# Cross attention with transposed scores and one bank per score group, and a new order of the steps on every engine

## The chip, the cores and the metric

The kernel runs on the 8 cores of one Trainium2 chip. Each core computes 2 of the 16 sequences of the batch by itself, and the cores exchange nothing. The metric is the device time of the slowest core in microseconds.

## The reference, cut to what matters

Two decoder layers on `x` of 16 sequences x 128 tokens x 256 features, each block followed by a residual add and a layer norm (without weights). `ctx` is 16 x 128 x 128, `pos` 16 x 128 x 2.

```python
def cross(x, ctx, pos, Wq, Wkv, Wout, bout):            # 32 heads of 8
    q = (x @ Wq).reshape(b, n, 32, 8)
    k, v = split(ctx @ Wkv, 2)                          # each reshaped to heads
    q, k = apply_axial_rope(q, pos), apply_axial_rope(k, pos)
    w = softmax(einsum('bqhd,bkhd->bhqk', q, k) / sqrt(8))
    return einsum('bhqk,bkhd->bqhd', w, v).reshape(b, n, 256) @ Wout + bout

x = ln(x + self_attention(x))    # 16 heads of 16, biases, causal
x = ln(x + cross(x, ctx, pos, L0 weights))
x = ln(x + lora_ffn(x))          # 256 -> 1024 -> 256 with gelu, top 2 of 8 rank-8 adapters
x = ln(x + latent_attention(x))  # 16 heads, low-rank q and kv, causal
x = ln(x + cross(x, ctx, pos, L1 weights))
x = ln(x + bit_ffn(x))           # activations rounded to 8 bits, weights to -1, 0, 1
```

All in float32. The head sizes are small: a cross head has 8 features, a self head 16.

## The kernel before

The program has six phases (self, cross0, lora, latent, cross1, bit), each for the sequences s = 0 and 1 of the core. A phase of a sequence is cut into named steps, and each of the engines TensorE, ScalarE, VectorE and GpSimd has a function for its part of a step, with waits on semaphores that count the parts done. What sets the order is a table (SCHEDULE, L86): one line per phase and sequence, `<` and `>` for the sequence before and after in the row of twelve units. All four engines walk the same table, and each runs the steps for which it has a function; an engine works strictly in this order.

Attention goes by groups of 4 heads (HG), a group being one bank of 128 x 512 scores: 4 groups per sequence in self and latent, 8 in cross. One group takes these steps:
- S (TensorE): scores. Self and cross multiply the transposed q rows (`qkT`) with a block-diagonal copy of the keys (`kdiag`, made by GpSimd in kT, L1359), 64 rows of the array at a time, so that the two groups of a pair stand in the two halves of the array. Causal phases first add a mask by a product with the identity (L546).
- R, M (VectorE): maximum of each row and head, then `shifted` = scores - maximum, read from the bank.
- X (ScalarE): exponential of `shifted` into `probs`.
- PT (TensorE, ScalarE): four transposes of `probs` into two banks, two copies to `probsT`.
- PV: values times `probsT`, 32 columns of the array per head, with a column of ones for the sums. In self and cross the result is transposed: ScalarE copies it (`ov_sb`) and PO transposes it back.
- PO or, in latent, PV (VectorE): reciprocal of the sums, multiply into `o_sb`.

Then oT, y (transposes of `o_sb`, product with the output weights), z (residual add), stats, var, xn (layer norm, its power on GpSimd). The eight banks: two for scores, two for transposed probabilities, two for values, `front` (bank 6) for q, k, v and transposes ahead of the scores, `back` (bank 7) for y and the prep steps. The front steps of cross are kx (k product, rotation on VectorE, sum on GpSimd), kT, v, xT, q, qT, each reading `front` empty before the next may fill it. The prep steps multiply latent's weights together while cross0 runs. SyncE issues all loads in one queue, most at the start; two groups of them wait for prep steps (L402, L405).

## Time and profile before

| | us |
|---|---|
| time, median of 3 runs | 258.09 (257.82 to 263.32) |
| time of the profiled execution | 257.71 |
| its span on core 6, the slowest | 255.6 |
| spans of the 8 cores | 251.2 to 255.6 |
| TensorE, VectorE, ScalarE, GpSimd busy | 215.6, 174.2, 120.5, 68.4 |

The profile shows one execution on one core. "Busy" of TensorE counts from the start of a product to its modelled end, so it is not a measure of its rate; "PEld" are the loads of its stationary operand. A row of the timeline has start, duration, engine, line of the program, operation and tiles; an idle time before it stands in brackets with what ended it. PEclk is the granted clock of TensorE, 1.00 for the higher of its two levels, 2.4 GHz, 0.5 for the lower, 1.2 GHz.

The last z add of a block (sequence 1) starts at 51.02 us in self, 100.71 in cross0, 231.87 in cross1; in latent the one of sequence 0 starts at 173.42. The table by stretches below is cut there.

### The profile page before, as it was taken

Reading aid. Unit: us, or ns where it says so; the run is one execution under the profiler, and the core shown is the slowest. Engines: PE = TensorE matmul, PEld = TensorE weight load, DVE = VectorE, ACT = ScalarE, POOL = GpSimd, SP = SyncE. Lnnn points to the kernel's source line nnn. Section 1 sums busy time; section 2 is a strip of 40 time slices with the busy share of each in tenths; the row PEclk is TensorE's granted clock in tenths of the full one; section 3 lists DMA queues with packets and bytes.
Section 4 is the critical chain, followed back from the end, with each engine's and each line's share of the span. In section 5 each row is a group of like instructions: output and inputs, shape, how many; then the busy total and the mean of one; then the engine's idle time right before and its main releaser. Section 6 shows DMA issues by size and latency. Waiting matters only on the chain.

```text
span 255.6 us, 4323 instructions; the slowest of 8 cores (251.2 to 255.6 us)
## 1 busy us (share of the span) xinstructions
PE 215.6 (84%) x1448; PEld 145.3 (57%) x1448; DVE 174.2 (68%) x450; ACT 120.5 (47%) x289; POOL 68.4 (27%) x91
## 2 busy tenths in 40 slices
PE   8489997898999899888898899989898899683662
PEld 8134454465645458767786789878574355351131
DVE  0296465685668862684488665797898857769983
ACT  2045444347665574676323253334345465644450
POOL 3044017216201000501473033465317300012111
PEclk9999997999999999999999999999999979979555
DMA  5689999200040019300000000000005000000001
GB/s 97 185 188 320 329 277 319 95 0 0 3 164 0 4 67 268 162 0 3 0 1 4 0 0 3 0 3 0 0 0 190 0 0 3 0 0 3 1 0 41
DMA packets 9365, 17.43 MB, mean 68 GB/s; under 512 B 4256, under 2 KB 6560, under 8 KB 8320
## 3 DMA queue, kind: packets, MB, share of 16 engines
q1 hardware_dynamic: 9344, 17.16, 22.4%
q8 instruction: 12, 0.20, 0.3%
q14 instruction: 9, 0.07, 0.1%
HBM read 16.89 MB, written 0.26 MB: 67 GB/s over the span
## 4 chain that ended last, share of the span: by engine, by line
PE 53%; DVE 23%; issue 9%; ACT 6%; POOL 5%; DMA 3%; SPq 0%; POOLq 0%; DVEq 0%; ACTq 0%
PE bank L555 10%; PE bank L564 7%; PE bank L588 6%; DVE row_max L1058 3%; PE bank L728 3%; PE bank L520 3%; PE bank L524 3%; DVE shifted L1066 3%; DMA w_self<-in_self_qkv 3%; PE bank L633 2%; PE bank L693 2%; POOL kdiag L1359 2%; PE bank L463 2%; DVE xs L1130 2%; PE bank L583 2%
## 5 line engine op out<-in xcount | busy, mean ns | idle before, releaser
L1058 DVE TENSOR_REDUCE row_max<-bank 128x4 f32<-128x512 f32 x48 | 32.8, 684 | 12.0 <-PE bank L555 10.6
L841 ACT ACTIVATE probs<-shifted 128x512 f32<-128x512 f32 x48 | 30.3, 632 | 20.1 <-DVE shifted L1066 19.4
L1066 DVE TENSOR_TENSOR shifted<-bank,row_max 128x512 f32<-128x512 f32 x48 | 33.2, 691 | 4.2
L850 ACT COPY probsT<-bank 128x256 f32<-128x256 f32 x96 | 30.7, 370 | 5.4 <-PE bank L564 5.0
L564 PE MATMUL bank<-ident,probs 128*128 128x128 f32 x192 | 32.5, 294 | 0.0
L555 PE MATMUL bank<-kdiag,qkT 64*128 64x512 f32 x80 | 30.8, 640 | 0.8 <-DVE shifted L1066 0.6
L1374 POOL TENSOR_TENSOR rs<-var,minus_half 128x1 f32<-128x1 f32 x12 | 6.6, 548 | 88.5 <-DVE var L1126 88.5
L564 PEld LDWEIGHTS bank<-ident,probs 128*128 128x128 f32 x192 | 22.1, 148 | 9.1 <-issue 7.1
L858 ACT COPY ov_sb<-bank 128x128 f32<-128x128 f32 x40 | 10.6, 265 | 25.3 <-PE bank L588 24.6
L588 PE MATMUL bank<-probsT,v_cross 128*32 128x128 f32 x256 | 17.0, 300 | 5.9 <-ACT probsT L850 5.1
L1359 POOL TENSOR_TENSOR kdiag<-qkT,cross_mask 128x512 f32<-128x512 f32 x16 | 17.2, 1106 | 3.2 <-ACT qkT L809 3.2
L1101 DVE RECIPROCAL rec<-bank 128x4 f32<-128x4 f32 x48 | 8.5, 176 | 13.7 <-PE bank L595 12.6
L588 PEld LDWEIGHTS bank<-probsT,v_cross 128*32 128x32 f32 x256 | 7.6, 112 | 13.1 <-issue 7.0
L1391 POOL TENSOR_TENSOR kdiag<-kdiag 128x512 f32<-128x512 f32 x8 | 10.6, 1324 | 14.4 <-DVE kdiag L1053 7.3
L555 PEld LDWEIGHTS bank<-kdiag,qkT 64*128 64x128 f32 x80 | 8.6, 184 | 8.1 <-issue 4.6
L1103 DVE TENSOR_TENSOR o_sb<-bank,rec 128x32 f32<-128x32 f32 (+2 forms) x48 | 11.3, 235 | 1.7
L595 PE MATMUL bank<-ident,ov_sb 128*128 128x128 f32 x40 | 12.2, 305 | 0.0
L1345 POOL TENSOR_TENSOR qk<-rot_a,rot_b 128x256 f32<-128x256 f32 x4 | 3.8, 952 | 25.3 <-DVE rot_b L1016 25.3
L595 PEld LDWEIGHTS bank<-ident,ov_sb 128*128 128x128 f32 x40 | 5.9, 148 | 7.6 <-issue 6.1
L1130 DVE TENSOR_SCALAR xs<-z,mv,rs 128x256 f32<-128x256 f32 x12 | 7.0, 586 | 4.6 <-POOL rs L1374 4.6
L520 PE MATMUL bank<-qcT,w_cat 128*128 128x128 f32 x64 | 8.8, 281 | 1.4 <-issue 0.9
L693 PE MATMUL bank<-xT,w_lora_w 128*128 128x128 f32 x64 | 9.8, 275 | 0.0
(206 smaller groups left out, 427.0 us busy)
## 6 DMA issues: line engine op xcount, KB each, us to landing
raw<-in_lat_o SPq DMA_DIRECT2D x1, 2048.0 KB, 19.1
w_lora_w<-in_lora_w SPq DMA_DIRECT2D x1, 1280.0 KB, 21.2
raw<-in_lat_kv SPq DMA_DIRECT2D x1, 1024.0 KB, 9.6
w_lora_w<-in_lat_q SPq DMA_DIRECT2D x1, 1024.0 KB, 12.4
w_lora_w<-in_lora_w SPq DMA_DIRECT2D x1, 1024.0 KB, 5.8
raw<-in_bit_gate SPq DMA_DIRECT2D x1, 1024.0 KB, 6.9
raw<-in_bit_val SPq DMA_DIRECT2D x1, 1024.0 KB, 12.3
raw<-in_bit_out SPq DMA_DIRECT2D x1, 1024.0 KB, 14.3
```

Of the source, the lines that this page charges most:

```text
L520: mm = pe.matmul(front[:, j * T:(j + 1) * T], w_cat[:, HG * g + j, 0:128], qcT[:, s, :], start=True, stop=True)
L555: mm = pe.matmul(sbank[:, :], qkT[rows, s, g * 2 // ph.groups, :], keys.rearrange("p h t -> p (h t)"), start=not ph.causal, stop=True)
L564: mm = pe.transpose(pT_bank[j // 2][:, j % 2 * T:(j % 2 + 1) * T], probs[:, g % 2, j, :], ident[:, :])
L588: mm = pe.matmul(pv_bank[g % 2][OVW * j:OVW * (j + 1), 0:T], v[:, s, h * step:h * step + OVW], probsT[:, g % 2, j, :], start=True, stop=True)
L595: pe.transpose(pv_bank[g % 2][:, T:2 * T], ov_sb[:, g % 2, :], ident[:, :]).then_inc(sem["po_ps"], 1)
L693: pe.matmul(bank[q][:, f * T:(f + 1) * T], w["lora_w1"][:, c, cols], xT[:, s, c, :], start=(f == 0 and c == 0), stop=False, skip_group_che ...
L841: nc.scalar.activation(probs[:, g % 2, :, :], shifted[:, g % 2, :, :], ACT.Exp, scale=float(ph.scale)).then_inc(sem["p_exp"], 1)
L850: nc.scalar.copy(probsT[:, g % 2, 2 * j:2 * j + 2, :].rearrange("p h t -> p (h t)"), pT_bank[j][:, 0:2 * T]).then_inc(sem["pT_sb"], 1)
L1058: V.tensor_reduce(row_max[:, g % 2, :], s_bank[g % 2][:, :].rearrange("p (h t) -> p h t", h=HG), AX_X, ALU.max).then_inc(sem["row_max"], 1)
L1066: V.tensor_tensor(shifted[:, g % 2, :, :], s_bank[g % 2][:, :].rearrange("p (h t) -> p h t", h=HG), bc(row_max[:, g % 2, :], 2, T), ALU.su ...
L1130: V.tensor_scalar(xs[:, (ph.index + 1) % 2, s, :], z[:, s, :], mv[:, s, 0:1], rs[:, s, :], ALU.subtract, ALU.mult).then_inc(sem["xn_ready" ...
L1359: P.tensor_tensor(kdiag[:, s, HG * g:HG * (g + 1), :], bc(qkT[:, s, 2 + chunk, :], 1, HG), bc(mask, 2, T), ALU.mult).then_inc(sem["k_diag" ...
```

## The change

**Cross attention** is computed in another way. Two copies of q and k are kept with gaps between their numbers (`qx`, `kx`, a number at every second place). S_quad multiplies four groups at once, 32 rows of the array each, into banks 0 to 3. VectorE takes only the row maxima, negated, and writes them into the gaps of q (R); in the gaps of k stand ones. E transposes q with its maxima, GpSimd makes a block-diagonal copy of it (`qdiag`), and C multiplies the keys with it: this gives the scores again, transposed and less their maximum. ScalarE takes the exponential straight from the bank into `probsT` (X_cross). PV multiplies values, padded with zeros so that four groups add up in one bank, and then ones for the sums in the same layout; N divides four groups at a time into `oT`. The steps M, PT, PO and oT are gone from cross.

**Self** computes its four groups in one step S with 32-row tiles. **Self and latent** have a bank for each score group, transpose the probabilities back into that same bank, and copy them out in one piece of 128 x 512. The weights of cross1 are loaded into the tiles of cross0 once cross0 is done. **The order** is now a table with a row of steps for each engine by itself (ORDER), where `>` names later units.

TensorE in the last third of cross1, sequence 1. Before, scores (L555), values (L588), transposes of probabilities (L564) and of outputs (L595) alternate:

```order
L555 MATMUL bank0<-kdiag,qkT 128x512
L555 MATMUL bank1<-kdiag,qkT 128x512
L595 MATMUL bank5<-ident,ov_sb 128x128
L588 MATMUL bank4<-probsT,v_cross 32x128 x4
L564 MATMUL bank2<-ident,probs 128x128 x2
L564 MATMUL bank3<-ident,probs 128x128 x2
L595 MATMUL bank4<-ident,ov_sb 128x128
L588 MATMUL bank5<-probsT,v_cross 32x128 x4
```

Now, there:

```order
L591 MATMUL bank0<-kdiag 128x512
L591 MATMUL bank1<-kdiag 128x512
L591 MATMUL bank2<-kdiag 128x512
L591 MATMUL bank3<-kdiag 128x512
L604 MATMUL bank5<-probsT,v_pad 32x128 x4
L607 MATMUL bank5<-probsT,ones_pad 32x128 x4
```

The transposes are gone, the second scores (L591, its operands are views of `kdiag`) fill four banks, and each group has four value and four ones products.

TensorE between self and cross0. Before, the front steps of cross0, sequence 0 (L484, L490, L454, L433, L467) stand among the steps of self, sequence 1:

```order
L555 MATMUL bank1<-kdiag,qkT 128x512
L611 MATMUL bank7<-ident,o_sb 128x128 x2
L484 MATMUL bank6<-w_cross0_kv,ctxT 128x256
L588 MATMUL bank4<-probsT,v_self 32x128 x4
L633 MATMUL bank7<-w_self,oT 128x256 x2
L564 MATMUL bank2<-ident,probs 128x128 x2
L564 MATMUL bank3<-ident,probs 128x128 x2
L490 MATMUL bank6<-ident,qk 128x128 x2
L454 MATMUL bank6<-w_cross0_kv,ctxT 128x256
L433 MATMUL bank6<-ident,xs 128x128 x2
```

Now the same steps follow the two prep steps (L769), which follow the last step of self:

```order
L769 MATMUL bank7<-raw,w_lora_w1 128x64 x16
L530 MATMUL bank6<-w_cross0_kv,ctxT 128x256
L536 MATMUL bank6<-ident,qk 128x128 x2
L544 MATMUL bank6<-ident,qk 128x128 x4
L499 MATMUL bank6<-w_cross0_kv,ctxT 128x256
L478 MATMUL bank6<-ident,xs 128x128 x2
L512 MATMUL bank6<-w_cross0_q,xT 128x256 x2
L520 MATMUL bank6<-ident,rot_a 128x128 x2
L530 MATMUL bank6<-w_cross0_kv,ctxT 128x256
L562 MATMUL bank0<-kdiag,qkT 128x512
```

The keys' gap transpose (L544) is new. On VectorE the first rows were the qk add (L1000) and then sixteen operations on the angles; now the angles come first, and then qk (L1138):

```order
L1101 SCALAR_TENSOR_TENSOR ang<-turns,ang 128x8
L1103 SCALAR_TENSOR_TENSOR ang<-turns,ang 128x8
L1107 TENSOR_SCALAR ang<-ang 128x16
L1138 TENSOR_TENSOR qk<-bank6,w_self 128x512
L1112 COPY cos_x<-turns 128x8
```

The diff, cut to its core:

```diff
-SCHEDULE = [
...
-    "X1 PT0 <PO7 S2 S3 <oT0 R2 M2 PV0 X2 PT1 R3 M3 PO0 <y <stats PV1 X3 PT2 S4 S5 R4 M4 PO1 PV2 X4 PT3 R5 M5 <var "
...
+ORDER = {
+    "PE": [
...
+        "C0 E1 C1 PV0 PV1 PV2 PV3 C2 C3 PV4 PV5 >xqT PV6 PV7 >GV0 >GV1 >GV2 y",
...
-        s_bank, pT_bank, pv_bank = bank[0:2], bank[2:4], bank[4:6]
+        s_bank, pv_bank = bank[0:4], bank[4:6]
...
+        kdc = [kd[s][:, 0:1024].rearrange("p (h t) -> p h t", h=8) for s in range(NB)]
+        qdiag = [kd[s][:, 1024:3072].rearrange("p (c j t) -> p c j t", c=4, j=HG) for s in range(NB)]
+        kTx = [kd[s][:, 3072:3584].rearrange("p (c t) -> p c t", c=4) for s in range(NB)]
+        qTx = [kd[s][:, 3584:4096].rearrange("p (c t) -> p c t", c=4) for s in range(NB)]
...
+            sp.wait_ge(sem["y_ps"], cross0.at("y_ps", NB - 1))
+            sp.wait_ge(sem["xb_ready"], cross0.at("xb_ready", NB - 1))
+            load_weights(4)
...
+                def S_quad(s, i, ph=ph):
+                    before = (ph, s - 1) if s else (phases[ph.index - 1], NB - 1)
+                    if i:
+                        pe.wait_ge(sem["row_max"], ph.at("row_max", s, QG - 1))
+                    elif before[0].kind == "cross":
+                        pe.wait_ge(sem["p_exp"], before[0].at("p_exp", before[1]))
+                    else:
+                        pe.wait_ge(sem["pT_sb"], before[0].at("pT_sb", before[1]))
+                    pe.wait_ge(sem["qkT_sb"], ph.at("qkT_sb", s))
+                    pe.wait_ge(sem["k_diag"], ph.at("k_diag", s, i))
+                    for r in range(QG):
+                        rows = slice(32 * r, 32 * r + 32)
+                        keys = kdc[s][rows, HG * i:HG * i + HG, :]
+                        mm = pe.matmul(bank[r][:, :], qkT[rows, s, i, :], keys.rearrange("p h t -> p (h t)"),
+                                       start=True, stop=True)
+                    mm.then_inc(sem["quad_ps"], 1)
+                def E_step(s, i, ph=ph):
+                    pe.wait_ge(sem["qk_sb"], ph.at("qk_sb", s))
+                    pe.wait_ge(sem["gaps"], ph.at("gaps", s))
+                    pe.wait_ge(sem["row_max"], ph.at("row_max", s, QG * i + QG - 1))
+                    before = (ph, s - 1) if s else (phases[ph.index - 1], NB - 1)
+                    name = "o_T" if before[0].kind == "cross" else "o_norm"
+                    pe.wait_ge(sem[name], before[0].at(name, before[1]))
+                    for c in range(2):
+                        mm = pe.transpose(pv_bank[i][:, (2 + c) * T:(3 + c) * T],
+                                          qx[s][:, 128 * i + 64 * c:128 * i + 64 * c + 64, :].rearrange("p x e -> p (x e)"),
+                                          ident[:, :])
+                    mm.then_inc(sem["mT_ps"], 1)
+                def C_step(s, p, ph=ph):
+                    pe.wait_ge(sem["q_diag"], ph.at("q_diag", s, p))
+                    if p == 0:
+                        pe.wait_ge(sem["kE_sb"], ph.at("kE_sb", s))
+                    if p < 2:
+                        pe.wait_ge(sem["row_max"], ph.at("row_max", s, QG + 2 * p + 1))
+                    else:
+                        pe.wait_ge(sem["p_exp"], ph.at("p_exp", s, 2 * p - 3))
+                    for h in range(2):
+                        rows = slice(64 * h, 64 * h + 64)
+                        mm = pe.matmul(bank[2 * (p % 2) + h][:, :], kTx[s][rows, p, :],
+                                       qdiag[s][rows, p, :, :].rearrange("p j t -> p (j t)"), start=True, stop=True)
+                    mm.then_inc(sem["st_ps"], 1)
+                def PV_cross(s, g, ph=ph):
+                    i, r = g // QG, g % QG
+                    if g == 0:
+                        pe.wait_ge(sem["v_sb"], ph.at("v_sb", s))
+                    pe.wait_ge(sem["p_exp"], ph.at("p_exp", s, g))
+                    o_bank = pv_bank[i]
+                    for j in range(HG):
+                        c0 = PAD + 32 * (16 * i + 4 * j + r) - 8 * r
+                        pe.matmul(o_bank[32 * j:32 * j + 32, 0:T], v_pad[:, s, c0:c0 + 32], probsT[:, g % 2, j, :],
+                                  start=(r == 0), stop=(r == QG - 1), skip_group_check=True)
+                    for j in range(HG):
+                        mm = pe.matmul(o_bank[32 * j:32 * j + 32, T:2 * T], ones_pad[:, PAD - 8 * r:PAD - 8 * r + 32],
+                                       probsT[:, g % 2, j, :], start=False, stop=(r == QG - 1),
+                                       skip_group_check=True)
+                    mm.then_inc(sem["pv_ps"], 1)
...
+                    for r in range(HG):
+                        pe.matmul(s_bank[r][:, :], identb[:, :], causal[:, :, :].rearrange("p h t -> p (h t)"),
+                                  start=True, stop=False)
+                    for c in range(2):
+                        pe.wait_ge(sem["k_diag"], ph.at("k_diag", s, c))
+                        for r in range(HG):
+                            rows = slice(32 * r, 32 * r + 32)
+                            mm = pe.matmul(s_bank[r][:, 2 * T * c:2 * T * (c + 1)], qkT[rows, s, c, :],
+                                           kdiag[rows, s, 2 * c:2 * c + 2, :].rearrange("p h t -> p (h t)"),
+                                           start=False, stop=(c == 1))
+                            if c:
+                                mm.then_inc(sem["s_ps"], 1)
...
+                        mm = pe.transpose(s_bank[g % HG][:, j * T:(j + 1) * T], probs[:, g % 2, j, :], ident[:, :])
+                    mm.then_inc(sem["pT_ps"], 1)
...
+                def X_cross(s, g, ph=ph):
+                    act.wait_ge(sem["st_ps"], ph.at("st_ps", s, g // 2))
+                    act.wait_ge(sem["pv_ps"], ph.at("pv_ps", s, g - 2))
+                    nc.scalar.activation(probsT[:, g % 2, :, :].rearrange("p j t -> p (j t)"), bank[g % 4][:, :],
+                                         ACT.Exp, scale=float(ph.scale)).then_inc(sem["p_exp"], 1)
...
+                def row_max_cross(s, g, ph=ph):
+                    if g == 0:
+                        dve.wait_ge(sem["gaps"], ph.at("gaps", s))
+                    dve.wait_ge(sem["quad_ps"], ph.at("quad_ps", s, g // QG))
+                    V.tensor_reduce(qx[s][:, 32 * g:32 * g + HG, 1], bank[g % QG][:, :].rearrange("p (h t) -> p h t", h=HG),
+                                    AX_X, ALU.max, negate=True).then_inc(sem["row_max"], 1)
+                def N_step(s, i, ph=ph):
+                    dve.wait_ge(sem["pv_ps"], ph.at("pv_ps", s, QG * i + QG - 1))
+                    V.reciprocal(den_rec[:, :], pv_bank[i][:, T:2 * T]).then_inc(sem["den_rec"], 1)
+                    dve.wait_ge(sem["den_rec"], ph.at("den_rec", s, i))
+                    V.tensor_tensor(oT[:, s, i, :], pv_bank[i][:, 0:T], den_rec[:, :], ALU.mult).then_inc(sem["o_T"], 1)
...
+                    pool.wait_ge(sem["kx_ps"], ph.at("kx_ps", s))
+                    P.memset(kx[s][:, :, 1], 1.0).then_inc(sem["gaps"], 1)
+                    P.memset(qx[s][:, :, 1], 0.0).then_inc(sem["gaps"], 1)
                     pool.wait_ge(sem["kx_read"], ph.at("kx_read", s))
-                    P.tensor_tensor(qk[:, s, 2:4, :], rot_a[:, s, 2:4, :], rot_b[:, s, 2:4, :],
+                    P.tensor_tensor(kx[s][:, :, 0], kx[s][:, :, 0], rot_b[:, s, 2:4, :].rearrange("p c d -> p (c d)"),
...
+                def E_step(s, i, ph=ph):
+                    pool.wait_ge(sem["mT_sb"], ph.at("mT_sb", s, i))
+                    for p in (2 * i, 2 * i + 1):
+                        P.tensor_tensor(qdiag[s][:, p, :, :], bc(qTx[s][:, p, :], 1, HG),
+                                        bc(cross_mask[:, HG:2 * HG], 2, T), ALU.mult).then_inc(sem["q_diag"], 1)
```

## Rows read from the trace of the kernel before

**Rows 1.** The page: TensorE's busy time, its share of the span, instructions.
```profile
PE 215.6 (84%) x1448; PEld 145.3 (57%) x1448; DVE 174.2 (68%) x450; ACT 120.5 (47%) x289; POOL 68.4 (27%) x91
```

**Rows 2.** Stretches: length, busy us (instructions) by engine, PEclk, DMA share, GB/s.
```profile
0.00:51.02 51.02, 42.16 (x209) 23.36 (x210) 26.04 (x71) 20.00 (x47) 14.37 (x29) 0.97 0.80 227
51.02:100.71 49.69, 46.08 (x364) 28.46 (x363) 32.85 (x103) 30.57 (x83) 7.88 (x10) 1.00 0.18 54
100.71:173.42 72.71, 65.07 (x475) 56.73 (x474) 52.13 (x114) 30.82 (x62) 27.41 (x32) 1.00 0.06 23
173.42:231.87 58.45, 51.95 (x363) 32.29 (x361) 45.08 (x118) 31.55 (x86) 13.78 (x15) 0.94 0.06 21
231.87:255.60 23.73, 10.30 (x44) 4.50 (x42) 18.09 (x48) 7.53 (x13) 5.00 (x6) 0.58 0.03 11
```

**Rows 3.** Timeline of TensorE, one pair of groups of cross1.
```profile
214.98 1.13 PE L555 MATMUL bank<-kdiag,qkT 64*128 64x512 f32 x4
...
216.03 0.14 PEld L595 LDWEIGHTS bank<-ident,ov_sb 128*128 128x128 f32 x1 [0.76 <-issue]
...
216.29 0.43 PE L588 MATMUL bank<-probsT,v_cross 128*32 128x128 f32 x8
...
216.65 0.66 PE L564 MATMUL bank<-ident,probs 128*128 128x128 f32 x4
...
217.14 0.29 PE L595 MATMUL bank<-ident,ov_sb 128*128 128x128 f32 x1
...
219.80 1.13 PE L555 MATMUL bank<-kdiag,qkT 64*128 64x512 f32 x4
```

**Rows 4.** Groups by shape: busy us, mean ns of one, idle before.
```profile
L1066 DVE TENSOR_TENSOR shifted<-bank,row_max 128x512 f32<-128x512 f32 x48 | 33.2, 691 | 4.2
L1058 DVE TENSOR_REDUCE row_max<-bank 128x4 f32<-128x512 f32 x48 | 32.8, 684 | 12.0 <-PE bank L555 10.6 <-PE bank L550 1.3
...
L850 ACT COPY probsT<-bank 128x256 f32<-128x256 f32 x96 | 30.7, 370 | 5.4 <-PE bank L564 5.0
L841 ACT ACTIVATE probs<-shifted 128x512 f32<-128x512 f32 x48 | 30.3, 632 | 20.1 <-DVE shifted L1066 19.4
...
L1101 DVE RECIPROCAL rec<-bank 128x4 f32<-128x4 f32 x48 | 8.5, 176 | 13.7 <-PE bank L595 12.6 <-PE bank L583 0.9
```

**Rows 5.** Timeline: angles, first maximum, two score steps of self, a mask.
```profile
13.08 1.04 DVE L968 TENSOR_SCALAR ang<-ang 128x8 f32<-128x8 f32 x1
...
17.00 0.68 DVE L1058 TENSOR_REDUCE row_max<-bank 128x4 f32<-128x512 f32 x1
...
21.67 1.12 PE L555 MATMUL bank<-kdiag,qkT 64*128 64x512 f32 x2
...
23.05 1.12 PE L555 MATMUL bank<-kdiag,qkT 64*128 64x512 f32 x2
...
132.56 0.39 PE L546 MATMUL bank<-causal,identb 128*128 128x512 bf16 x1
132.79 1.05 PE L550 MATMUL bank<-kT,kdiag 128*128 128x128 f32 x8
```

**Rows 6.** Groups by shape: the rotation's product and its two halves, the sum.
```profile
L1016 DVE TENSOR_TENSOR rot_b<-bank,sin_x 128x128 f32<-128x128 f32 x16 | 3.8, 280 | 0.0
...
L1345 POOL TENSOR_TENSOR qk<-rot_a,rot_b 128x256 f32<-128x256 f32 x4 | 3.8, 952 | 25.3 <-DVE rot_b L1016 25.3
...
L1010 DVE TENSOR_TENSOR rot_a<-bank,cos_x 128x256 f32<-128x256 f32 x8 | 3.4, 421 | 5.4 <-PE bank L467 3.9 <-PE bank L484 1.5
```

**Rows 7.** Timeline of TensorE: a prep step, a q step of cross.
```profile
53.60 2.00 PE L646 MATMUL bank<-raw,w_lora_w 128*128 128x64 f32 x16
...
197.18 1.13 PE L467 MATMUL bank<-w_cross_q,xT 128*128 128x256 f32 x4 [0.52 <-ACT xT L790]
```

**Rows 8.** Loads: KB, us from issue to landing.
```profile
w_lora_w<-in_lora_w SPq DMA_DIRECT2D x1, 1024.0 KB, 5.8
...
raw<-in_bit_out SPq DMA_DIRECT2D x1, 1024.0 KB, 14.3
```

More of the change, by code:

```diff
@@ L37 @@
 HG = 4
+QG = 4
+PAD = 24
 PVW = 96
@@ L188, in build_decoder @@
                        h_round=2, hq_ready=2, hT_ps=2, hT_sb=2)
-    lora, cross1 = phases[2], phases[4]
+    cross0, lora, latent, cross1 = phases[1], phases[2], phases[3], phases[4]
     FRONT_READ = {"self": ["v_sb"], "cross": ["qkT_sb"], "lora": ["zT_sb"], "latent": ["q_abs", "q_read"],
@@ L473, in qkT_step @@
                     for c in range(4 if ph.kind == "self" else 2):
-                        mm = pe.transpose(front[:, c * T:(c + 1) * T], qk[:, s, c, :], ident[:, :])
+                        rows = qk[:, s, c, :] if ph.kind == "self" else qx[s][:, c * 128:(c + 1) * 128, 0]
+                        mm = pe.transpose(front[:, c * T:(c + 1) * T], rows, ident[:, :])
                     mm.then_inc(sem["qkT_ps"], 1)
@@ L548, in S @@
-                    if ph.kind == "latent":
-                        for j in range(HG):
-                            mm = pe.matmul(sbank[:, j * T:(j + 1) * T], qT[s][:, HG * g + j, :], kT[:, s, :],
-                                           start=False, stop=(j == HG - 1))
-                    else:
-                        rows = slice(g % 2 * 64, g % 2 * 64 + 64)
-                        keys = kdiag[rows, s, HG * (g // 2):HG * (g // 2 + 1), :]
-                        mm = pe.matmul(sbank[:, :], qkT[rows, s, g * 2 // ph.groups, :],
-                                       keys.rearrange("p h t -> p (h t)"), start=not ph.causal, stop=True)
@@ L931, in _ @@
                     "xqT": xqT_step, "gate": gate, "round": round_step, "hT": hT_step}
-            walk(phases, steps)
+            walk(phases, steps, "ACT")
         @block.vector
@@ L1300, in _ @@
                     "wsum": weight_scale, "ternary": ternary}
-            walk(phases, steps)
+            walk(phases, steps, "DVE")
         @block.gpsimd
@@ L1452 @@
 PREPS = 6
+Y_PREPS = (2, 6)
 def chunked(a):
```

231 lines of the change are left out of this document (140 added, 91 removed), and 71 rows, old and new, of tables (ORDER, SCHEDULE).

## The prediction

> **What bounds the kernel now.** I read the share line first [rows 1]: TensorE is busy 84% of the span, no other engine over 68%. Busy TensorE is not TensorE at its rate, so the next view is the table by stretches [rows 2], cut where the last z add of a block ends the block: self 51.0 us, cross0 49.7, lora with latent 72.7, cross1 58.5, bit 23.7. Weight loads tell the stretches apart: in lora with latent they take 56.7 of 72.7 us (TensorE is nearly packed), in the two cross blocks only 28.5 of 49.7 and 32.3 of 58.5. There the timeline of one pair of groups in cross1 [rows 3] shows why. The pair repeats every 4.82 us (214.98 to 219.80), and TensorE has work for about 3.1 of it: scores 1.06 (start to next start), then twice values 0.36 (216.29 to 216.65), probability transposes 0.49 (216.65 to 217.14), output transpose 0.2. The rest is a chain over engines: scores, maximum 0.68, subtraction 0.69, exponential 0.63, transposes, copies of 0.37, values [rows 4]. So cross is bound by a chain, lora with latent by TensorE, bit by a chain again (TensorE 10.3 of 23.7 us).
>
> **The change, part by part.** I walk the new order in program order with durations of these rows, hops of 0.05 us, and add against the span of 255.6; the profiled run took 257.7, 2.1 more, and the median of the runs, 258.1, lies 0.4 above that.
>
> Per cross group it removes the subtraction 0.69, two copies 0.74, a third copy, the four probability transposes 0.49, the output transpose, the reciprocal 0.18 and its multiply [rows 3, 4]. It adds the second scores product (a pair of 64-row tiles, as today, 1.06 for two groups), four ones products, and per four groups two transposes 0.3, a copy 0.38, two diagonals of GpSimd at 1.1 each and one wide reciprocal with multiply. TensorE's own work for four groups goes from 6.2 to: first scores 1.1, second scores 2.1, values and ones 4 x 0.58, transposes 0.5, that is 6.0. So it is no relief for TensorE; VectorE loses about 1.0 per group, ScalarE 1.0.
>
> Three operations have no row. First scores of four groups as four 32-row tiles: one 64-row tile alone took 1.12 and so did two of them [rows 3, 5], so four cost 1.1 if all run together, 2.2 if in twos; I take 1.1, since two tiles cost nothing over one. Values with ones, 16 instructions: eight take 0.36 when fed and 0.43 to their end [rows 3], so 0.45 to 0.72; I take 0.58. Reciprocal of 128x128: 128x4 takes 0.18 and a 128x128 product 0.28 [rows 4, 6], so 0.25 to 0.8; I take 0.4, twice per sequence, once of it on the path.
>
> What bounds cross now is a lock. The first scores of a sequence fill banks 0 to 3, and the second scores go to the same four, so first scores of the next sequence wait for the last exponential of this one. Each sequence has a maximum phase (scores 1.1, four maxima 2.75, scores 1.1, and the diagonals behind the fourth maximum: 8.1 to the second scores) in which TensorE has little, and a product phase (4 x 1.06 + 7 x 0.58 + transposes 0.6 = 8.9) in which VectorE has nothing. They don't overlap: 17.0 per sequence.
>
> Block by block, after against before:
> - Self. VectorE now does the angles ahead of qk. They took 5.3 us, 2.1 of it in steps stretched from 0.17 to 0.58-1.04 while GpSimd made its diagonals [rows 5]; GpSimd is idle there now, so 3.2. The first maximum comes at 19.0 instead of 17.0 [rows 5]. The eight masked scores of both sequences cost 1.38 each before (21.67 to 23.05 [rows 5]), 11.0; fused, 4 x 0.23 for the masks (132.56 to 132.79), two halves of 0.43 and 0.25 of latency, 2.0 per sequence. Then VectorE runs: eight steps and the qk add to 25.5, exponential, transposes and copy to the next scores at 28.2, first maximum 30.2, eight steps to 35.8, tails and both y to 43.1. That is -7.9.
> - Cross0. TensorE's order now has both prep steps (2.0 each with a copy of 0.6 between them [rows 7]) and only then kx; before, kx, kT and v of sequence 0 stood inside self. From kx to the first scores everything goes through one bank: kx 0.6, rotation 1.0 (0.42 + 2 x 0.28), sum 0.95, transposes 0.45, copy 0.4, four wide transposes 0.65, copy 0.6, v with copy 1.0, x with copy 0.8, q 1.1, rotation 1.0, sum 0.95, transposes 0.45, copy 0.4, and hops: 11.1 [rows 4, 6, 7]. So 43.1 + 4.8 + 11.1 = 59.0 for the first scores, then 17.0 and 17.6, then 13.0 for four prep steps, the routing of lora behind the last products, H0, H1 and y. 63.5 against 49.7: +13.8, though H1 (2.7) is moved in from the next block.
> - Lora with latent. The same products, TensorE nearly packed. -2.7 for H1, +1.1 for one score step more, +1.0 for ScalarE, whose weight sums stand ahead of the zT copy and wait for the bit weights: these took 14.3 us to land [rows 8] and are now issued at about 103.7, that is 118. -0.6.
> - Cross1. Its front lies beside latent's work. Last latent y after 17.4, sequence 0 after 17.0 more, sequence 1 after 14.0: 48.4 against 58.5, -10.1.
> - Bit. Sequence 0 is now no further ahead of sequence 1, so VectorE has both: +0.6.
>
> Sum: -7.9 + 13.8 - 0.6 - 10.1 + 0.6 = -4.2, a span of 251.4 and a time of **253.5 us**.
>
> At nothing I cost: the new memsets of GpSimd (under the rotation, 0.6 against 1.0; without that cover 0.6 per sequence in cross0), the move of cross1's weights behind the bit weights (needed 15 us after they are issued), the wait of VectorE on lora's weights ahead of the rotation of q: they are issued at 48.7 and 1 MB took 5.8 [rows 8], so 54.5, against 55.6. That cover is 1 us thick.
>
> Rule against trace. After a 64-row pair the weight load of the next full transpose stood 0.76 us idle [rows 3]; after the column-tiled values the transposes start 0.36 after the values did, before these end at 0.43 [rows 3]. The Trainium skill (TensorEngine Tiling (Array Packing), Key Properties) says that changing the tiling mode drains the engine. The new order changes mode between products and values about 40 times. By that rule, with 0.1 us for each drain that my rows do not hold, the sum would be 4 us worse, inside the forecast's own range below; by the rows it stands, since the 1.06 holds the drain behind a pair and a switch behind values shows none.
>
> **Rivals.**
> 1. Faster, 244: steps in a row flow together. My 1.06 per pair holds 0.2 of latency, which two pairs one behind the other pay once (two instructions of 0.43 are 0.86), and values with ones may take 0.45. 16 pairs x 0.15 + 32 x 0.13 = 6.6, and 8 first scores at 0.9 give 1.6, most on the path, and 1 us more from an uncovered front: -9. For it: in lora, products in a row run without gaps. Against: each product step waits for an exponential or a diagonal.
> 2. Slower, 265: 32-row tiles run in twos. Small tiles issue at the old pace, so first scores of four groups cost 2.2 instead of 1.1, 8 x 1.1 = 8.8, and self's two fused steps 0.9 more each, 1.8; values with ones at 0.62, 32 x 0.04 = 1.3. All of it is on the path: +11.9. It decides from 2.0 us per four groups. For: no row has four tiles. Against: two run as one.
> 3. Late weights, 258: lora's 1 MB lands in 10 us instead of 5.8, VectorE stands before q's rotation, +3.5, with +1 in lora where cross1's weights come behind the bit weights.
> 4. Clock, in the range: TensorE works under half of the time from 47.9 to 66. Where it did so before, the granted clock fell to 0.58 [rows 2]; +3 at most.
> That the parts are not what they say I exclude from the order: the removed steps are gone on each engine.
>
> **Numbers.** The forecast with its own range 249 to 258 has 0.45 (0.15 of it below 252.9), rival 1 0.27, rival 2 0.15, rival 3 0.08, another 0.05. About 2%, 5.2 us, is what a measurement tells here: faster 0.43, within 0.38, slower 0.19. The range, 242 to 265, takes in rivals 1 and 3 and most of 2.
>
> **What would show it.** Right: first maxima of self at 19; first scores of cross0 near 59; about 17 us from one first scores to the next, with VectorE idle in the product phase; last z add of cross0 near 107, of cross1 near 228. Wrong: four first scores over 2 us; a pair of second scores under 0.9; VectorE waiting for a DMA near 50; cross0's last z before 100, which would mean that the front and the prep steps cost less than I gave them.

## The result, and the profile after

The changed kernel took **270.88 us** (median, 268.06 to 271.58), the kernel before 258.87 in the same comparison: ratio 1.046, 95% interval 1.035 to 1.056, slower. The profiled execution took 270.73, its span on the slowest core is 268.9. I had forecast 253.5 and a range of 242 to 265. In some executions, whatever the kernel, the cores of one die show a lower clock and a longer span than the others; the times given for the experiments below are those of executions without this.

The stretches of the changed kernel, cut at the same z adds as [rows 2] (columns as there; PEclk is the granted clock of TensorE):

```profile
0.00:46.91 46.91, 33.95 (x205) 21.46 (x206) 20.13 (x62) 17.66 (x34) 7.75 (x24) 0.82 0.78 227
46.91:116.25 69.34, 56.61 (x494) 32.84 (x495) 25.73 (x72) 21.02 (x43) 19.41 (x25) 0.83 0.06 19
116.25:196.56 80.31, 68.95 (x459) 60.23 (x463) 55.23 (x121) 31.13 (x58) 31.92 (x33) 0.91 0.15 50
196.56:243.32 46.76, 42.23 (x444) 26.08 (x444) 26.64 (x69) 18.46 (x37) 16.80 (x21) 1.00 0.08 27
243.32:268.90 25.58, 10.54 (x44) 4.63 (x42) 19.07 (x49) 7.77 (x13) 4.85 (x6) 0.64 0.03 11
```

| us | self | cross0 | lora, latent | cross1 | bit |
|---|---|---|---|---|---|
| before | 51.0 | 49.7 | 72.7 | 58.5 | 23.7 |
| forecast | 43.1 | 63.5 | 72.1 | 48.4 | 24.3 |
| after | 46.9 | 69.3 | 80.3 | 46.8 | 25.6 |

Where the clock column reads 1.00 (cross1) the block is 1.6 us under the forecast; where it reads 0.82, 0.83 and 0.91 the block is 4 to 8 us over it; in bit, where it reads 0.64 now and 0.58 before, it is 1.3 over. [Rows 2] have 1.00 in the same cross0 and lora. The timeline of TensorE shows what the lower level does. In self, the masks and the fused scores of four 32-row tiles; then cross0's front chain and its first scores, and the same product once more at the full clock:

```profile
17.84 1.91 PE L670 MATMUL bank<-causal,identb 128*128 128x512 bf16 x4
19.68 2.09 PE L676 MATMUL bank<-kdiag,qkT 32*128 32x256 f32 x16
...
54.53 0.51 PE L536 MATMUL bank<-ident,qk 128*128 128x128 f32 x2 [1.92 <-POOL qk L1503]
55.50 0.66 PE L544 MATMUL bank<-ident,qk 128*128 128x128 f32 x4 [0.46 <-ACT qkT L932]
56.83 1.22 PE L499 MATMUL bank<-w_cross_kv,ctxT 128*128 128x256 f32 x2 [0.67 <-ACT kdiag L937]
58.61 0.66 PE L478 MATMUL bank<-ident,xs 128*128 128x128 f32 x2 [0.56 <-ACT v_pad L921]
59.73 2.07 PE L512 MATMUL bank<-w_cross_q,xT 128*128 128x256 f32 x4 [0.46 <-ACT xT L913]
63.72 0.70 PE L520 MATMUL bank<-ident,rot_a 128*128 128x128 f32 x2 [1.92 <-POOL rot_a L1495]
64.88 1.22 PE L530 MATMUL bank<-w_cross_kv,ctxT 128*128 128x256 f32 x2 [0.46 <-ACT qkT L927]
66.03 2.09 PE L562 MATMUL bank<-kdiag,qkT 32*128 32x512 f32 x8
...
86.07 1.14 PE L562 MATMUL bank<-kdiag,qkT 32*128 32x512 f32 x8
```

First scores of four groups take 2.09 at 66.03 and 1.14 at 86.07; the q step takes 2.07 where [rows 7] have 1.13. No pause in this chain is over 1.92 us, but there is one ahead of nearly every step. Its first two steps still ran at the full clock (two transposes 0.51, four 0.66, where later two take 0.70); the clock then fell to 1.2 GHz and stayed there:

```profile
52.00:56.00 4.00, 1.61 (x10) 0.94 (x8) 0.82 (x3) 0.96 (x2) 2.41 (x5) 1.00 0.53 166
56.00:76.00 20.00, 14.75 (x44) 6.64 (x43) 5.80 (x13) 3.78 (x9) 5.95 (x9) 0.50 0.05 20
```

From kx to the first scores the chain took 14.1 us (51.96 to 66.03), where my walk has 11.1.

Two waits are new. ScalarE's weight sums of bit stand ahead of the zT copy and wait for the load:

```profile
127.28 1.91 ACT L1016 ACTIVATE w_self<-raw 128x2048 bf16<-128x2048 f32 x1 [3.80 <-DMA raw<-in_bit_out]
129.10 0.19 ACT L1016 ACTIVATION_READ_ACCUMULATOR w_self<-raw 128x1 f32 x1
129.19 0.35 ACT L1028 COPY zT<-bank 96x256 f32<-96x256 f32 x1
```

The second stands at the start of self. With the angles ahead of the qk add, the add stands behind the load of the positions as well, and TensorE, done with its qk product at 8.8, pauses 5.39 us:

```profile
10.28 0.37 DVE L1092 TENSOR_SCALAR turns<-ang 128x4 f32<-128x4 f32 x2 [10.28 <-DMA ang<-in_pos]
```
```profile
14.18 1.12 PE L520 MATMUL bank<-ident,qk 128*128 128x128 f32 x4 [5.39 <-DVE qk L1138]
```

### The profile page after: what moved, and what is told of

It is laid out like the page before. It is cut to its first block, busy times and chain, and to the rows that moved or that the text cites. A ratio compares the mean times of both kernels' runs of the same rounds, so it can differ in the third digit from the quotient of the medians.

```text
span 268.9 us, 4356 instructions; the slowest of 8 cores (262.3 to 268.9 us)
## 1 busy us (share of the span) xinstructions
PE 212.3 (79%) x1641; PEld 145.2 (54%) x1648; DVE 146.8 (55%) x370; ACT 96.0 (36%) x185; POOL 80.7 (30%) x109
## 4 chain that ended last, share of the span: by engine, by line
PE 52%; DVE 17%; ACT 10%; DMA 8%; issue 8%; POOL 3%; SPq 1%; DVEq 0%; POOLq 0%; ACTq 0%
PE bank L591 6%; DMA raw<-in_bit_out 5%; PE bank L756 5%; PE bank L562 3%; PE bank L639 3%; PE bank L643 3%; PE bank L604 3%; DMA ang<-in_pos 3%; PE bank L686 2%; ACT w_self L1016 2%; PE bank L512 2%; PE bank L607 2%; DVE rot_a L1203 2%; PE bank L660 2%; PE bank L769 1%
## 5 line engine op out<-in xcount | busy, mean ns | idle before, releaser
L1203 DVE TENSOR_REDUCE rot_a<-bank 128x4 f32<-128x512 f32 x32 | 19.9, 682 | 15.4 <-PE bank L562 15.3
L971 ACT ACTIVATE probsT<-bank 128x512 f32<-128x512 f32 x32 | 17.5, 595 | 24.4 <-PE bank L591 18.0
L1510 POOL TENSOR_TENSOR kdiag<-kdiag,cross_mask 128x512 f32<-128x512 f32 x16 | 16.3, 1041 | 23.4 <-ACT kdiag L941 23.4
L591 PE MATMUL bank<-kdiag 64*128 64x512 f32 x64 | 16.8, 628 | 0.9 <-POOL kdiag L1510 0.7
L562 PE MATMUL bank<-kdiag,qkT 32*128 32x512 f32 x64 | 11.7, 809 | 4.3 <-DVE rot_a L1203 4.2
L1196 DVE TENSOR_REDUCE row_max<-bank 128x4 f32<-128x512 f32 x16 | 11.0, 685 | 5.8 <-PE bank L676 4.6
L604 PE MATMUL bank<-probsT,v_pad 128*32 128x128 f32 x256 | 13.4, 281 | 0.8 <-ACT probsT L971 0.7
L979 ACT ACTIVATE probs<-shifted 128x512 f32<-128x512 f32 x16 | 10.1, 631 | 9.3 <-DVE shifted L1218 8.9
L686 PE MATMUL bank<-ident,probs 128*128 128x128 f32 x64 | 11.1, 307 | 1.3 <-ACT probs L979 1.2
L1218 DVE TENSOR_TENSOR shifted<-bank,row_max 128x512 f32<-128x512 f32 x16 | 11.1, 691 | 1.2
L965 ACT COPY kdiag<-bank 64x512 f32<-64x512 f32 x8 | 4.6, 579 | 18.5 <-PE bank L639 18.4
L686 PEld LDWEIGHTS bank<-ident,probs 128*128 128x128 f32 x64 | 8.2, 156 | 4.3 <-ACT probs L979 3.4
```

Of the source, the lines that this page charges most:

```text
L562: mm = pe.matmul(bank[r][:, :], qkT[rows, s, i, :], keys.rearrange("p h t -> p (h t)"), start=True, stop=True)
L591: mm = pe.matmul(bank[2 * (p % 2) + h][:, :], kTx[s][rows, p, :], qdiag[s][rows, p, :, :].rearrange("p j t -> p (j t)"), start=True, stop= ...
L604: pe.matmul(o_bank[32 * j:32 * j + 32, 0:T], v_pad[:, s, c0:c0 + 32], probsT[:, g % 2, j, :], start=(r == 0), stop=(r == QG - 1), skip_gro ...
L686: mm = pe.transpose(s_bank[g % HG][:, j * T:(j + 1) * T], probs[:, g % 2, j, :], ident[:, :])
L971: nc.scalar.activation(probsT[:, g % 2, :, :].rearrange("p j t -> p (j t)"), bank[g % 4][:, :], ACT.Exp, scale=float(ph.scale)).then_inc(s ...
L1203: V.tensor_reduce(qx[s][:, 32 * g:32 * g + HG, 1], bank[g % QG][:, :].rearrange("p (h t) -> p h t", h=HG), AX_X, ALU.max, negate=True).the ...
```

## The experiments

**Theory:** the new order leaves TensorE a pause ahead of each short step of self's start and of cross0's front, the granted clock falls there, and that is the miss. **Rivals:** the DMA wait above; the tail of cross0 with its four prep steps; the serial front itself; a clock that falls for what the new products draw, so that more work would make it worse.

### Cause by cause

**The DMA wait, sums moved behind it** (order of ScalarE, lora's second sequence):

```diff
-xT ru0 wabs0 zT wabs1 spread wabs2 >xT H0 H1 >down D0 D1
+xT ru0 zT spread >xT wabs0 H0 wabs1 H1 wabs2 >down D0 D1
```

> The changed kernel with one thing moved: ScalarE's three weight sums of bit, which wait for the bit weights, stand behind the zT copy, the spread copy and the xT copy of latent, around the hidden steps of lora's second sequence, instead of ahead of them. Theory A (the DMA wait at 127.28 held the zT copy, and with it H0 and down, and this is the larger part of lora's 8.2 us over the forecast): the zT copy comes near 127.5, the first hidden product of sequence 1 near 128 instead of 130.1, the down product near 132 instead of 135.67, and TensorE's pause goes; 3 to 5 us less, about 266 to 268. Rival B (VectorE sets the stretch, the sums only fill ScalarE's idle time): within 1 us of the changed kernel's 270.9.

Measured: 277.92, ratio 1.071 (1.059 to 1.084), 7 us slower than the changed kernel; lora with latent takes 82.4 us on the median core instead of 78.4. The wait itself went, but the 5.7 us of sums now lie between gelu and latent's norm. On a core whose lora began at 114.73:

```profile
126.29 0.37 ACT L1028 COPY zT<-bank 96x256 f32<-96x256 f32 x1 [4.34 <-PE bank L796]
...
130.58 1.91 ACT L1016 ACTIVATE w_self<-raw 128x2048 bf16<-128x2048 f32 x1
132.39 0.19 ACT L1016 ACTIVATION_READ_ACCUMULATOR w_self<-raw 128x1 f32 x1
132.60 1.28 ACT L1039 ACT_TABLE_LOAD   x1
133.89 0.60 ACT L1039 ACTIVATE kdiag<-bank 128x512 f32<-128x512 f32 x1
134.39 1.90 ACT L1016 ACTIVATE w_self<-raw 128x2048 bf16<-128x2048 f32 x1
```

Both theories missed: sums and gelu are one queue, and the time comes back behind them. Counted from the end of cross0, latent's down product (L615) starts 18.1 us behind it instead of 19.4, but the transposes of its normed result (L624) 27.1 instead of 23.8.

**Prep steps moved ahead**, so that the bit weights are issued early:

```diff
-prep0 prep1 kx kT kE v xT q qT >kx S0 >kT
+prep0 prep1 kx prep2 kT kE prep3 v xT q prep4 qT >kx S0 prep5 >kT
...
-prep3 >zT prep4 >H0 prep5 >H1 y
+>zT >H0 >H1 y
```

> The changed kernel with the four later prep steps (1.08 us of TensorE each, copies of 0.59) moved from the tail of cross0 into the pauses of its front chain, behind kx, kE, q and the second kx; the bit weights are therefore issued near 70 instead of 113. Theory A (tail and weights: the preps hold y of sequence 1 and the weights hold ScalarE at 127): cross0's last z add comes 3 to 4 us earlier, near 112, the DMA wait of ScalarE is gone and lora's second sequence starts 3 to 5 us earlier, in all 6 to 9 us less, about 262 to 265. Rival B (the preps fill pauses anyway, and y of sequence 1 waits for the hidden products ahead of it): 2 us less at most from the tail, only the weights' part is left, 266 to 268.

Measured: 270.11 and 272.06, the time of the changed kernel, where both theories had it shorter. But the profiled cores lie between 257.9 and 268.2 us, the one at a clock of 0.906, the other at 0.868: the work got shorter, and the slowest core, which is the time, did not. The wait of ScalarE is gone on every core.

**Dummy products in the pauses of self's start and cross0's front** (13 and 24):

```diff
+def fill(s, k):
+    for _ in range(k):
+        pe.matmul(spot[:, 0:128], ones[:, :], ones[:, :], start=True, stop=True)
```

> The changed kernel with dummy products of 128x128 (nobody reads them) in the pauses of TensorE: 13 around self's first qk transposes and 24 in cross0's front chain, 0.22 us each at full clock. Theory A (the clock fell because TensorE stood between short steps): the masks of self take 0.9 instead of 1.91, the fused scores about 1.1 instead of 2.09, first scores of cross0 1.1 instead of 2.09 twice, q 1.1 instead of 2.07; self ends 2 to 3 us earlier, cross0's block is 3 to 6 us shorter, 262 to 266 in all. Rival B (the lower clock is the chip's power limit and not set by pauses): the steps stay at 2.09, the dummies cost 0.44 each, and the time rises by 3 to 8 us, to 274 to 279.

It took 263.13, a single run, 8 us under the changed kernel, and in the profiled one cross0 takes 63.3 us on the core whose clock stays at 1.00 in it, 68.0 where it is at the lower level for 13.6 us. More work on TensorE made the kernel faster, so it is not the amount of work that lowers the clock. The dummies multiply ones, so this run alone says little of what real products draw; the one pause put into the kernel before, below, does.

**kx, kT, kE and v of cross0's first sequence back inside self** (all four engines; TensorE's order):

```diff
->PT2 >PO0 oT0 >PV1 >PV2 >PO1 >PT3 y
-PO2 PV3 PO3 oT0 y
-prep0 prep1 kx kT kE v xT q
+>PT2 >PO0 oT0 >>kx >PV1 >PV2 >PO1 >PT3 y
+>kT PO2 PV3 PO3 >kE oT0 >v y
+prep0 prep1 xT q
```

> The changed kernel with kx, kT, kE and v of cross0's first sequence moved back into self's second sequence, on all four engines, as the kernel before had it (there without kE). Theory A (the serial chain in front of cross0 is on the path with its whole length): self's end moves out by 0 to 2 us, first scores of cross0 come 6 us after that earlier, near 61 instead of 66, 4 to 6 us less in all, 265 to 267. Rival B (self pays for it, since VectorE and the one front bank are taken there): self ends 3 us or more later and the sum stays within 2 us of 270.9.

Measured 268.27 and 269.92, ratio 1.037 (1.013 to 1.061), 1 to 3 us under the changed kernel. The median core's cross0 ends 2 us earlier, self's end 1.4 later, its cross0 3.8 shorter. The first scores did come near 59 on a core at 255.6, but not sooner, since VectorE then stood for lora's weights ahead of q's rotation, which is my rival 3:

```profile
54.99 0.42 DVE L1149 TENSOR_TENSOR rot_a<-bank,cos_x 128x256 f32<-128x256 f32 x1 [8.09 <-DMA w_lora_w<-in_lora_w]
```

In the changed kernel that wait is absent: the front chain, long as it is, covers the load.

### The clock by itself

**Dummies in every longer pause up to latent**, 114 of them; no other edit:

> The changed kernel with dummy products (128x128, nobody reads them, 0.22 us each at full clock) in every longer pause of TensorE up to latent: some 28 in self's first sequence, 15 at self's end, 30 in cross0's front chain, 9 ahead of the second first scores of its second sequence, 12 and 11 around the q steps of lora and latent. Theory A (pauses of TensorE lower the clock, and the clock is the whole of the miss): the blocks take what the undisturbed cores show, self 42 to 43, cross0 63 to 64, lora 44, latent 47, cross1 29.5, bit 25.6, each core near 252 to 254 in span, lower clock for under 10 us ahead of bit. Rival B (only half of it is the clock): spans stay above 258 at a clock of 0.93 or more.

Measured 258.24 to 261.75, ratio 1.006 (0.998 to 1.013): some 10 us under the changed kernel, and as fast as the kernel before. Core 0, cut as above:

```profile
0.00:41.97 41.97, 38.26 (x294) 29.02 (x297) 20.06 (x61) 17.40 (x34) 7.75 (x24) 1.00 0.87 250
41.97:105.35 63.38, 59.16 (x588) 40.55 (x587) 25.76 (x72) 20.91 (x43) 19.45 (x25) 1.00 0.09 30
105.35:179.09 73.74, 69.13 (x505) 60.87 (x509) 55.36 (x121) 31.22 (x58) 31.87 (x33) 1.00 0.15 48
179.09:226.02 46.93, 42.24 (x444) 26.10 (x444) 26.67 (x69) 18.46 (x37) 16.77 (x21) 1.00 0.08 26
226.02:251.50 25.48, 10.28 (x44) 4.41 (x42) 19.09 (x49) 7.76 (x13) 4.85 (x6) 0.66 0.03 11
```

251.5 us, with cross0 at 63.4 on all eight cores. What is left above that on the other cores (up to 259.2 us) is for the most part the DMA wait, now to be seen alone: cross0 ends at 105 to 106 on all, and where the load lands sets lora and latent. They take 73.7 us on the four cores with landings from 113.8 to 115.1 (core 0 below), 75.0 and 75.2 on two with 117.0 and 117.3, 78.0 with 117.2 and 79.5 with 119.0 (core 5) on the two where TensorE, waiting for ScalarE, also fell to the lower clock for 3.4 us.

```profile
114.13 1.91 ACT L1023 ACTIVATE w_self<-raw 128x2048 bf16<-128x2048 f32 x1 [1.56 <-DMA raw<-in_bit_out]
...
118.96 1.91 ACT L1023 ACTIVATE w_self<-raw 128x2048 bf16<-128x2048 f32 x1 [5.59 <-DMA raw<-in_bit_out]
```

**One pause put into the kernel before** (VectorE does the angles ahead of the first qk add, as the change has it):

> The kernel before with one thing taken from the change: VectorE does the angles ahead of the first qk add, so that TensorE pauses some 5 us longer ahead of the first qk transposes. Theory A (such a pause lowers the granted clock): one or two stretches of the lower level appear between 12 and 22, where the kernel before had none, and self is 3 to 6 us longer than 48.9, more than the 2 to 3 us of the later qk add alone. Rival B (the clock is set by what the change's new products draw): no lower level there, self 2 to 3 us longer.

Measured 264.03 to 264.76, ratio 1.019 (1.009 to 1.028). Stretches of core 1, first of the kernel before, then of this one; and TensorE at the first qk transposes, in the kernel before and behind the longer pause:

```profile
12.00:22.00 10.00, 9.24 (x29) 3.75 (x30) 7.36 (x18) 5.33 (x9) 3.86 (x5) 1.00 0.93 274
```
```profile
12.00:25.00 13.00, 11.73 (x20) 4.84 (x21) 3.48 (x9) 4.89 (x7) 2.71 (x3) 0.50 0.95 300
```
```profile
10.50 0.66 PE L474 MATMUL bank<-ident,qk 128*128 128x128 f32 x4 [0.88 <-DVE qk L1000]
```
```profile
12.13 1.12 PE L474 MATMUL bank<-ident,qk 128*128 128x128 f32 x4 [2.81 <-DVE qk L1000]
13.92 2.07 PE L450 MATMUL bank<-w_self,xT 128*128 128x256 f32 x4 [0.68 <-ACT qkT L804]
```

The pause grew by less than the 5 us that I expected, from 0.88 to between 1.59 and 4.89 over the cores, by where the positions landed. On core 1 the add comes 1.6 us later than in the kernel before, and self ends 5.6 later (55.27 against 49.63); by medians of the cores 3.1 and 6.3 later (55.2 against 48.9), so that the later add is about half of it, and the rest goes with the steps at the lower clock, as at 12.13 and 13.92. The cores bear that out against each other: core 6, whose add stood 1.9 us behind that of core 1 (13.29 against 11.38) but whose clock was low for 3.4 us only, ended self at 53.15. None of the change's products is in this kernel, so they are not what the clock fell for. The angles ahead of qk are the step of my own sum that I had booked as a gain of 2.1 us on the angles and a loss of 2.0 at the first maximum.

**The qk add first again in the changed kernel** (and ScalarE's qkT copy ahead of the sines):

> The changed kernel with VectorE's qk add ahead of the angles again, and ScalarE's qkT copy ahead of the sines. Theory A (the angles ahead of qk make TensorE pause 5.4 us at 8.8 and the clock falls there): no lower level between 12 and 20, masks 0.9, first maximum near 16 to 17, self 2 to 4 us shorter, about 267 to 269 in all, and cross0 keeps its own low stretch. Rival B (the lower level of self comes from a later stretch): self within 1 us of 44.5.

Self 41.4 instead of 44.5 on the median core, but cross0 72.0 instead of 69.4, and 268.41 to 271.35 in all (ratio 1.040, 1.027 to 1.053), the changed kernel's time. What was won in one block was lost in the next, where the clock was low for 17 to 34 us again. Nor did self keep the full clock on every core: on core 7, where TensorE stood 3.09 us for a load ahead of its qk product, it was low for 13.6 us and self took 46.9.

### The other terms

**The wide reciprocal for 32 of 128 columns**, on top of the kernel with dummies, whose blocks repeat:

```diff
-V.reciprocal(den_rec[:, :], pv_bank[i][:, T:2 * T])
+V.reciprocal(den_rec[:, 0:32], pv_bank[i][:, T:T + 32])
```

> The changed kernel with dummies in all pauses up to latent (so that its blocks repeat on every core), and the wide reciprocal of cross done for 32 of 128 columns, the multiply reading these four times: this leaves three quarters of the denominators out. Theory A (the reciprocals lie in VectorE's idle product phase; only the one ahead of the last y of cross1 is on the path): cross0 stays at 63.4 within 0.3, cross1 0.6 to 0.8 less than 29.5 to 30.4. Rival B (one per sequence is on the path, as the prediction had it): 0.65 x 2 less in each cross block, 62.1 and 28.2 to 29.1.

The reciprocal took 0.35 instead of 0.96; cross0 63.2 instead of 63.4 on all cores, cross1 0.5 less, a little under Theory A. So my term was wrong twice and with little effect: the price is 0.96, not 0.4, and in cross0 nearly none of it is on the path.

**Dummies in bit's pauses of the kernel before:**

> The kernel before with dummy products of 128x128 in bit's pauses alone (18, 9 and 12), where its granted clock is at the lower level in 18 to 20 of 23.8 us. Theory A (bit is a chain over VectorE and ScalarE with TensorE's 10 us in it, of which the lower level doubles a part): bit 22 to 23 instead of 23.8, spans 1 to 2 us shorter. Rival B: bit 23.8 as before; the cure is worth something to the changed kernel only, whose pauses are its own.

Bit took 25.6 instead of 23.8, ratio 1.013 (1.011 to 1.016). Both theories missed. The lower level fell from some 20 us of bit to 5 or 6, and bit got longer all the same. The row of 12 did that: on core 0 it runs from 242.78 to 246.5, and the last transposes, whose input VectorE had done at 244.5, start only at 246.37, 18.4 us behind the end of cross1 instead of 15.8. The row of 18 held nothing up: the step behind it waits for VectorE and starts 5.15 us behind that end, as before, and so does the step behind the 9 (11.46), though the products ahead of it were 1.7 us shorter. Up to there VectorE sets bit's pace, and the clock is worth nothing; what it is worth at the end this run doesn't show.

### Putting it together

**Prep steps ahead, dummies in what is left of the pauses, qk add first:**

> The changed kernel with all three cures: the prep steps moved into the pauses of cross0's front chain, dummy products in what is left of TensorE's pauses up to latent, and the qk add ahead of the angles. Theory A (everything from the clock and the tail): self 40 to 42, cross0 58 to 61, lora 44, latent 47, cross1 29.5, bit 25.6, a span of 245 to 249, 4 to 8 us under the kernel before. Rival B (the tail of cross0 was covered): 250 to 253, the same as the kernel before.

It took 255.37 and 256.85, ratio 0.987 (0.972 to 1.002). Lora and latent take 73.7 on all eight cores: with the weights early nothing is left of 75 to 79.5. Cross0 took 65.0, not 58 to 61, since the prep steps had filled the wait for the routing in its tail; without them TensorE stood 3.31 us there and the clock fell for 6.8 us. Core 7:

```profile
40.43:105.43 65.00, 58.93 (x566) 40.07 (x565) 25.76 (x73) 20.83 (x43) 19.48 (x25) 0.95 0.28 74
105.43:179.16 73.73, 69.86 (x510) 60.82 (x509) 55.36 (x121) 31.10 (x58) 31.87 (x33) 1.00 0.05 14
```

**The same with 12 dummies in that tail, y ahead of the hidden products, and dummies in cross1 and bit:**

```diff
->zT >H0 >H1 y
+fs9 fs3 >zT y >H0 >H1
```

> The kernel with all cures (prep steps in cross0's front chain, dummy products, qk add ahead of the angles), and more of the same: 12 dummies ahead of the zT transposes in cross0's tail, y of sequence 1 ahead of the hidden products, 9 ahead of the second first scores of cross1's last sequence, and 18, 2, 8 and 12 in bit's pauses. Theory A (what is left is clock too): cross0 62 to 63.5 instead of 65.2 with its end earlier by the moved y, no lower level in cross0 and cross1, bit 23.5 to 25 instead of 25.6 with less than 10 us at the lower level, spans of 247 to 250, 1 to 2.5% under the kernel before. Rival B (bit is bound by VectorE, its clock does not matter): bit stays at 25.6, spans 250 to 251.

**250.2 us** (249.68 to 250.81), **ratio 0.969, interval 0.967 to 0.971**: it beats both kernels, the one before by 3.1%. The clock reads 1.00 up to the end of cross1 on all cores, and the cores agree within 1 us:

```profile
core 1: 247.5 us, clock 0.995
...
core 5: 246.5 us, clock 0.990
```

Self 40.1, cross0 57.4 (y now earlier, so that more of lora's work lies in the next block, 78.4), cross1 46.9, bit 24.2 on the median core.

**The same without its 155 dummies:**

> The fastest kernel so far (prep steps in cross0's front chain, qk add ahead of the angles, y ahead of the hidden products, dummies in the pauses) without its 155 dummy products, nothing else changed. Theory A (the dummies hold the clock and it is worth most of the gain): spans of 255 to 263 that differ from core to core, lower clock for 40 to 60 us, 3 to 5% slower than with the dummies. Rival B (the new places of the real steps alone fill the pauses): spans of 248 to 251 and a clock over 0.93 ahead of bit.

Measured 263.26 and 263.79, the cores of the first between 254.1 and 261.4 at clocks of 0.887 to 0.911:

```profile
core 5: 261.4 us, clock 0.887
core 6: 254.1 us, clock 0.904
```

13 us for products that nobody reads; the better order of the real steps alone brings the changed kernel from 270.9 to 263.5, still slower than before.

## Why the prediction was wrong, by its steps

**The step that failed is rival 4**, "Clock, in the range: +3 at most". I had seen that TensorE would work under half of the time in cross0's front, put +3 on it, and walked everything else at full clock. The profiled core is 17.4 us over the clean one of the kernel with dummies (268.9 against 251.5): 4.9 in self, 6.0 in cross0, 6.6 in lora and latent, nothing in the rest. Not all of it is the clock. Of the 4.9 in self, 1.1 lie ahead of the first qk transposes (14.18 against 13.05), since the positions landed at 10.28 on the one core and at 8.05 on the other. Of the 6.6 some 1.5 are the DMA wait: with the same landing, 11 us behind the end of cross0, lora and latent took 75.2 on a core at the full clock, against 73.7 with early landings. The other 15 us or so are the clock, five times the term. On the metric, the slowest core, filling the pauses gave back 10 us (270.9 to between 258.2 and 261.8); the 5 to 8 us that even this lies over 253.5 are mostly the late weights of bit, below. That pauses are the cause of the lower clock is shown from both sides: filling them takes the lower level away, and one added pause brings it into the kernel before. Rows of the kernel before could have warned me: [rows 2] have 0.94 in cross1 and 0.58 in bit. I named only the second, and no row stands behind the +3.

The Trainium skill (TensorE: Matmul & The Clock Gate, "A second HAM failure mode: psum-queue depth-cycling") tells of a kernel in which short idle times between groups of products, frequent enough, made the clock swing between its two levels. The trace agrees that short pauses suffice: between 47.5 and 56.0 no pause is over 1.92 us, and the clock falls. In this stretch it did not swing, but stayed at the lower level from 56.0 to 76.

**The walk held, within 2 us a block.** On the clean core against the forecast: first maximum 17.85 (19.0), first scores of cross0 58.68 (59.0), from there to the next first scores 17.2 (17.0), last z of cross0 105.35 (107), of cross1 226.02 (228), span 251.5 (251.4). By blocks 42.0 (43.1), 63.4 (63.5), 73.7 (72.1), 46.9 (48.4), 25.5 (24.3). That the totals agree to 0.1 us is partly luck: the blocks miss by up to 1.6 us each way and cancel, and core 0, where the positions land at 8.05, is one of the best of eight. My sign was right in four blocks; in lora with latent I had 0.6 us less than before, and it took 1.0 more on the clean core and 7.6 more on the profiled one. What I hadn't seen is that the same pauses that I counted as idle time also reprice the steps between them.

**Late weights of bit.** I had them issued at 103.7 and landed at 118, priced at 1.0. In the kernel with dummies they are issued at 102.8 to 103.9 and land between 113.8 and 119.0, and lora with latent goes from 73.7 to 79.5 us over these landings: 1.5 as a wait alone (landing at 117), up to 5.8 where the landing is later still and its pause costs the clock too, and that core is the slowest. The mechanism was right, the size was not.

**Rival 1** (faster, 244) did not come, though values with ones took 0.46 a group where I had 0.58 and it 0.45 (79.45 to 79.91), and two pairs in a row took 1.92 instead of 2.12: at full clock cross0 is still 63.4 long, so what this saves doesn't show in the block. **Rival 2** (slower, 265, by tiles in twos) gives nearly the right time for a wrong reason: four 32-row tiles take 1.14 at full clock, as one 64-row tile did; 2.09 is the lower clock. A reader who checks only "four first scores over 2 us" in this trace would take it for proof of rival 2, so this sign needed the clock beside it. **Rival 3** did not happen, and happened at once when the front was moved ahead. **The drains** of the mode changes (the Trainium skill, TensorEngine Tiling (Array Packing), Key Properties) are not the nothing that I read behind values. The same rows of cross0:

```profile
78.39 1.13 PE L591 MATMUL bank<-kdiag 64*128 64x512 f32 x4
79.45 0.42 PE L604 MATMUL bank<-probsT,v_pad 128*32 128x128 f32 x8
79.69 0.40 PE L607 MATMUL bank<-probsT,ones_pad 128*32 128x128 f32 x8
79.91 0.40 PE L604 MATMUL bank<-probsT,v_pad 128*32 128x128 f32 x8
...
81.60 0.40 PE L607 MATMUL bank<-probsT,ones_pad 128*32 128x128 f32 x8
81.93 1.99 PE L591 MATMUL bank<-kdiag 64*128 64x512 f32 x8
83.85 0.43 PE L604 MATMUL bank<-probsT,v_pad 128*32 128x128 f32 x8
```

A pair takes 1.06 when values follow (78.39 to 79.45), but two pairs in a row take 1.92 (81.93 to 83.85), 0.96 each. A row of ones products takes 0.33 when a pair follows (81.60 to 81.93), 0.22 when values do (79.69 to 79.91). So a change of mode goes with a gap of some 0.1 us both ways, as the rule would have it; no run separates the drain itself from what else changes with the mode. My start-to-start prices of 1.06 and 0.36 held the gap already, so that nothing was to be added: the sum was right, the reading behind it was not.

**What I cost at nothing** shows in no wait of cross0 and cross1 (memsets, cross1's weights). Bit came out 1.2 over: 1.8 more than before where I had 0.6. The clock doesn't explain that, as it was low for 18 us of bit now and for 20 before, and my term started from the latter; the cause stays open. In the fastest kernel, with the lower level in 5 us of bit at most, bit is 24.2, so filling its pauses is worth 1.4.

What stays open: which pause is enough to make a given core fall. The lower level of the changed kernel begins at 11.7 to 13.9 us on its cores but lasts 3 to 10, and in cross0 17 to 34 us; I can say which stretches are at risk, not which core falls.

## What to carry to other kernels

Price a pause of TensorE twice: as time, and as the steps behind it at the lower level of the clock; when a reorder makes a dense stretch into a serial chain of short steps, walk that chain at the lower clock too, and let that be the slower rival. Idle work is a tool: move real steps (here the prep steps) into such pauses, fill the rest with products nobody reads, no more of them than the pause holds (a row of 12 that ran past its pause made bit of the kernel before 1.8 us longer), and look at the spread over the cores, since the slowest one is the time. Before moving a wait out of an engine's way, ask what that engine must still do behind it.
